# Splitting every second message tile of a graph sum into two rounded parts

### Which function is being tuned?

```python
def _graph_encoder(x, edge_index, edge_type, W_rel, W_root, b_rgcn, W_gcn, b_gcn):
    ...
    mean = agg.reshape(N_REL, n, -1) / jnp.maximum(cnt, 1.0).reshape(N_REL, n, 1)
    h1 = jnp.einsum('rni,rio->no', mean, W_rel) + x @ W_root + b_rgcn
    xw = h1 @ W_gcn
    ...
```

### What was edited?

In a ring of eight, the tiles 1, 3, 5 and 7 are now treated in another way; tiles 0, 2, 4 and 6 stay. ScalarE multiplies the gathered messages by their weights and rounds them to `mhi`. VectorE computes message times weight minus `mhi` into `mlo`. The matrix `hot1` of such a tile is a plain 0/1 one, without the weight, and TensorE multiplies it with `mhi` and with `mlo`, both in rounded float32. VectorE does the four subtractions of a round after building the matrices 5 and 7 and at the round's end, ahead of its second addition. ScalarE begins with this after it has split `wg`.

```diff
-            hotd = sb("hotd", [P, RING, P])
+            hotd = sb("hotd", [P, RING // 2, P])
+            hot1 = sb("hot1", [P, RING // 2, P], f32r)
+            mhi = sb("mhi", [P, RING // 2, DIM], f32r)
+            mlo = sb("mlo", [P, RING // 2, DIM], f32r)
...
                     split_weights_high(act, wg, wghi, s_wgh)
+                    groups = pairs(act)
+                    with act.Fori(0, GROUPS // 2) as i:
+                        with act.If(i * 2 < groups):
+                            for u in range(1, RING, 2):
+                                act.wait_ge(s_mg[u], i * 16 + 16)
+                                act.wait_ge(s_us, i * RING + (u + 1))
+                                nc.scalar.activation(mhi[:, u // 2, :], mg[:, u, :], ACT.Copy,
+                                                     scale=weight[:, ds(i * RING + u, 1)]).then_inc(s_mh, 1)
...
+                    def rest(i, u):
+                        dve.wait_ge(s_mh, i * (RING // 2) + (u // 2 + 1))
+                        v.scalar_tensor_tensor(mlo[:, u // 2, :], mg[:, u, :], weight[:, ds(i * RING + u, 1)],
+                                               mhi[:, u // 2, :].bitcast(f32), ALU.mult, ALU.subtract).then_inc(s_ml, 1)
...
                                 dve.wait_ge(s_us, t + 1)
-                                v.tensor_scalar(hotd[:, u, :], iota16[:, 0:P], etab[:, ds(t, 1), F_DLOC], weight[:, ds(t, 1)],
-                                                ALU.is_equal, ALU.mult).then_inc(s_hd, 1)
+                                if u % 2:
+                                    v.tensor_scalar(hot1[:, u // 2, :], iota16[:, 0:P], etab[:, ds(t, 1), F_DLOC], None,
+                                                    ALU.is_equal).then_inc(s_hd, 1)
+                                else:
+                                    v.tensor_scalar(hotd[:, u // 2, :], iota16[:, 0:P], etab[:, ds(t, 1), F_DLOC], weight[:, ds(t, 1)],
+                                                    ALU.is_equal, ALU.mult).then_inc(s_hd, 1)
+                                if u in (5, 7):
+                                    rest(i, u - 4)
                                 if u == GT - 1:
                                     with dve.If(i > 0):
                                         add(i * 2, i * RING + RING, i * 2 + 1, 1)
+                            rest(i, 5)
+                            rest(i, 7)
                             add(i * 2 + 1, i * RING + (RING + GT), i * 2 + 2, 0)
...
                                     pe.wait_ge(s_hd, i * RING + (u + 1))
-                                    pe.wait_ge(s_mg[u], i * 16 + 16)
-                                    for a, w in ((0, 512), (512, 256)):
-                                        last = nc.tensor.matmul(banks(2 * g, DIM)[:, a:a + w], hotd[:, u, :], mg[:, u, a:a + w],
-                                                                start=(q == 0), stop=(q == GT - 1))
+                                    if u % 2:
+                                        pe.wait_ge(s_ml, i * (RING // 2) + (u // 2 + 1))
+                                        parts = ((hot1, mhi, u // 2), (hot1, mlo, u // 2))
+                                    else:
+                                        pe.wait_ge(s_mg[u], i * 16 + 16)
+                                        parts = ((hotd, mg, u),)
+                                    for n, (h_, m_, at) in enumerate(parts):
+                                        for a, w in ((0, 512), (512, 256)):
+                                            last = nc.tensor.matmul(banks(2 * g, DIM)[:, a:a + w], h_[:, u // 2, :], m_[:, at, a:a + w],
+                                                                    start=(q == 0), stop=(q == GT - 1 and n == len(parts) - 1))
                                     last.then_inc(s_us, 1)
```

More of the change, by code:

```diff
@@ L1565, in gnn_kernel @@
             mg = sb("mg", [P, RING, DIM])
-            hotd = sb("hotd", [P, RING, P])
+            hotd = sb("hotd", [P, RING // 2, P])
+            hot1 = sb("hot1", [P, RING // 2, P], f32r)
+            mhi = sb("mhi", [P, RING // 2, DIM], f32r)
+            mlo = sb("mlo", [P, RING // 2, DIM], f32r)
+            s_mh, s_ml = sem("messages_high"), sem("messages_split")
             s_mg = [sem(f"messages_in{u}") for u in range(RING)]
```

### What does the profiler show before the change?

One profiled execution on the slowest core, in us unless ns is written; L12 is line 12 of the kernel. 1 busy time (PEld: TensorE's weight loads), 2 busy tenths in 40 slices (PEclk: granted clock), 3 DMA queues, 4 the chain that ended last, 5 costly groups with the idle time before them and its releaser, 6 DMA issues. The chain is left out here.

```text
span 2528.9 us, 45851 instructions
## 1 busy us (share of the span) xinstructions
PE 2287.2 (90%) x14080; PEld 1796.5 (71%) x14081; DVE 1414.9 (56%) x2060; ACT 680.0 (27%) x1007; POOL 700.7 (28%) x686
## 2 busy tenths in 40 slices
PE   6989895788779659699999999999999997999999
PEld 4756642677666325388888888888888884555878
DVE  8899898999737572234444444444444432433322
ACT  4277500455421041112322232222223210000210
POOL 0000000000028677304444444411111115776000
PEclk9999997899979879899999999999999998999999
DMA  3000010211131247235556556655655538887022
GB/s 115 2 1 0 24 42 22 74 62 62 60 87 43 115 146 311 95 130 175 187 193 218 190 183 207 211 192 182 218 197 187 192 138 305 301 293 273 1 67 78
DMA packets 135155, 352.66 MB, mean 139 GB/s; under 512 B 26765, under 2 KB 50370, under 8 KB 134968
## 3 DMA queue, kind: packets, MB, share of 16 engines
q1 hardware_dynamic: 78344, 171.17, 19.6%
q0 software_dynamic: 37168, 127.24, 15.5%
q10 hardware_dynamic: 19584, 53.49, 5.5%
HBM read 257.02 MB, written 94.81 MB: 139 GB/s over the span
## 5 line engine op out<-in xcount | busy, mean ns | idle before, releaser
L1523 PE MATMUL PS<-whi,ghi 128*128 (+1 forms) x1752 | 463.1, 345 | 0.0
L1523 PE MATMUL PS<-whi,glo 128*128 (+1 forms) x1752 | 451.4, 339 | 0.0
L1523 PE MATMUL PS<-wlo,ghi 128*128 (+1 forms) x1752 | 448.7, 337 | 0.0
L170 POOL DMA_INDIRECT slot_of<-slot_table,slot_at x176 | 196.6, 1117 | 796.0 <-DMA slot_table<-region_x 734.9
L1372 POOL DMA_INDIRECT region_h<-h_dram,rtab x137 | 151.7, 1107 | 615.0 <-PE PS L1509 607.3
L1407 ACT CAST ghi<-PS 128x768 fp32r<-128x768 f32 x147 | 117.7, 801 | 746.1 <-issue 363.3
L1523 PEld LDWEIGHTS PS<-wlo,ghi 128*128 128x128 f32 x1752 | 268.1, 188 | 39.7
L1523 PEld LDWEIGHTS PS<-whi,glo 128*128 128x128 f32 x1752 | 267.2, 188 | 38.3
L1523 PEld LDWEIGHTS PS<-whi,ghi 128*128 128x128 f32 x1752 | 268.3, 189 | 32.7
L1453 DVE TENSOR_TENSOR glo<-PS,ghi 128x768 fp32r<-128x768 f32 x147 | 140.8, 958 | 254.5 <-ACT ghi L1407 254.5
L1466 DVE COPY region_h<-PS 128x768 f32<-128x768 f32 x136 | 130.0, 956 | 238.2 <-PE PS L1523 234.7
(11 more groups left out here) (279 smaller groups left out, 2997.5 us busy)
## 6 DMA issues: line engine op xcount, KB each, us to landing
wraw<-in_L_gnn_W_rel_dram SPq DMA_DIRECT2D x34, 2304.0 KB
msg_dram<-region_h ACTq DMA_DIRECT2D x136, 384.0 KB
msg_dram<-CT SPq DMA_DIRECT2D x54, 384.0 KB
region_h<-uv_rows SPq DMA_DIRECT2D x10, 640.0 KB, 3.8
ct_dram<-CT SPq DMA_DIRECT2D x1, 6400.0 KB, 20.9
region_h<-ct_dram SPq DMA_DIRECT2D x10, 640.0 KB, 4.8
region_h<-m_rows SPq DMA_DIRECT2D x9, 640.0 KB, 5.5
region_p<-m_rows SPq DMA_DIRECT2D x8, 640.0 KB, 6.6
```

Source lines behind the costliest of these rows:

```text
L170: pool.indirect_dma_start(result[:, t:t + 1], None, table, bass.IndirectOffsetOnAxis(index[:, t:t + 1], 0)).then_inc(done[c % 2], 16)
L1523: last = nc.tensor.matmul(banks(2 + 2 * u, DIM)[:, a:a + w], g[:, u, k, :], w_[:, slot, k, a:a + w].rearrange("p o n -> p (o n)"), start=( ...
```

### What were the times without the change?

| what | value |
|---|---|
| profiled execution, its own time | 2530.72 us |
| its span, of the hardware profiler | 2528.9 us |
| message sums: first gather issued | 2099.7 us |
| first and last matmul start | 2106.6 and 2337.1 us |
| last gather issued | 2327.5 us |
| gather of one tile on GpSimd, mean of 176 | 961 ns |
| gather from issue to landing, median | 4.7 us |
| building one hotd (128x128) on VectorE, mean of 176 | 346 ns |
| adding one group, 128x768, PSUM and SBUF in, mean of 44 | 954 ns |
| TensorE from 2150 to 2200 us | 157 matmuls, busy 50.00 of 50.00 us, granted clock 1.00 |
| TensorE from 1900 to 1950 us, in the relations' products | 304 matmuls, busy 50.00 of 50.00 us, granted clock 1.00 |

### What did the forecast say?

TensorE bounds the message sums, gathers close behind; with the change, gathers at 1.41 us a tile end at 2351 us, plus 7.6 us gives 2359 instead of 2337.6, 21 us later: 2552 us, between 2524 and 2582.

### Faster or slower?

Change in run time: +1.1%.

With the change the kernel takes 2558.47 us, the median of 4 runs (2557.14 to 2561.99), against 2531.8 us for four runs of the kernel before (2528.84 to 2533.53): 26.7 us more. The ratio of the runs is 1.0109 with a 95% interval of 1.0091 to 1.0126 (1.0105 by the two medians). The profiled execution's own time is 2559.46 us, its span 2557.7 us.

What follows compares the result with a forecast made beforehand.

Steps and rivals of the forecast that it cites:

- Subtractions out of SBUF hold gathers up: Message-sum stage: four VectorE subtractions a round, both tensors in SBUF, some 0.95 us each, cost each gather about 0.16 us.
- A pace of 1.41 us a tile: Gathers in the message-sum stage: 1.25 us a tile plus about 0.16 us lost to subtractions, for 166 gathers.
- The hold at the start: Stage start: ScalarE not free until 2114.5 us, so tile 1 is used and the tenth gather issued at about 2117 us.
- The end of the stage: After the last gather: landing, weighting, subtracting and multiplying the last add about 7.6 us, ending at 2359 us.
- TensorE's saving is hidden behind the gathers alone: Message sums: a split tile needs 0.77 us of TensorE, not 1.29; the gathers' pace leaves 0.04 us a tile, 7 us.
- subtractions that block nobody: Other side: GpSimd not blocked, pace 1.25 us, stage ends near 2332 us, kernel about 2527 us; chance of faster 0.2.

### Why was the prediction right in its time and wrong in one step?

The prediction was 2552 us, slower by some 21 us; measured were 2558.5 us, 26.7 us more than before. The range held it, and the direction was right.

**The main cause.** The change takes the message sums from TensorE's pace to one set by two chains of nearly the same length: GpSimd's gathers, which VectorE's new subtractions hold up, and VectorE's order of work, which lets TensorE wait. The numbers: with the subtraction reading PSUM in place of the messages (which leaves them out of the low parts and keeps its length), the weights of the next stage split later and the low parts made earlier, all three at once, the kernel took 2535.9 us instead of 2558.5, 22.6 of the 26.7 us. Each edit alone gave 6.4, 4.4 and 2.1 us, the last not clear of the scatter; on top of the other two, the new order gave 11.0 us. The account that fits is that either chain, left alone, still holds the pace: with short gathers a round of eight tiles still took 10.38 us, and with the new order alone the gathers still took 1045 ns each. No share of the loss can therefore be given to one of them alone. Short gathers and the new order without the late split were not run together, so that the late split had no part in the 11.0 us is not shown.

A rival is TensorE's clock. From the first message matmul to the last the mean granted clock was 0.92 with the change and 0.99 before. But with short gathers and the late split it was 0.98, and the kernel took 2546.9 us; with the new order as well it was 0.96, and the kernel took 2535.9. So the clock does not decide the outcome; what part of the smaller gains came by way of it was not separated.

**Subtractions out of SBUF hold gathers up: right.** The mean gather went from 961 to 1060 ns; 53 of 176 took over 1.0 us, against 6 before, and 38 of these 53 ended 0.81 to 0.82 us after a subtraction did. With the same subtraction reading PSUM the mean was 957 ns. The kernel before, with nothing but such subtractions added, took 2565.0 us, against 2532.7 us without.

**A pace of 1.41 us a tile: right in sum, not in its parts.** From the tenth gather to the last it was 1.41 us (234.6 us for 166). The prediction had 1.25 us and 0.16 us of being held up. Measured were some 0.12 us of longer gathers (20.2 us in all, against 0.945 us for a free one; 2.8 us of this the kernel before had too) and 0.04 us of waits for buffers that TensorE freed late, which the prediction did not have. That the two came to the forecast sum is luck.

**The hold at the start: right.** The prediction had the tenth gather wait for TensorE's use of the second tile, which waits for ScalarE. ScalarE was not free before the weights were split, and the tenth gather was issued at 2119.8 us where 2117 was forecast. The stage itself began 2.1 us later than before, which no edit explains: among the kernels run, its first gather was issued between 2098.1 and 2103.0 us, with the same work ahead of it.

**The end of the stage: too short by 3 us.** From the last gather to the last matmul the trace has 10.5 us instead of 7.6 (9.7 in the kernel before). TensorE stood 1.91 us at the second tile of the last round, until 2356.5 us, and had the rest of the round to do from there, from 2356.98 to 2360.40 us at a granted clock of 0.50.

**TensorE's saving is hidden behind the gathers alone: this step failed.** The prediction looked at GpSimd's own pace of 1.25 us a tile as the only thing behind TensorE, and so said that with subtractions that block nobody the kernel would take about 2527 us. With gathers as short as before it took 2552.1 us, and with the hold at the start removed as well 2546.9. TensorE did need less: 8.0 us for a round of eight tiles instead of 10.32. But the low part of the second tile (tile 1) stood behind the addition of the round before, which waits for TensorE's last tile, and behind two matrices. TensorE was idle for 2.03 us there, and the round was 10.38 us long. VectorE's order, walked through one round by the durations that the trace before already had, shows such a wait: the addition (0.95 us), two matrices (0.35 us each) and the subtraction (estimated at 0.95 us) are 2.6 us, in which TensorE has one tile of 1.29 us to do, so it waits for some 1.3 us. With the change it waited 1.34 to 2.03 us there in 20 of the 22 rounds.

**What the change could have brought.** With nothing else in the way, the gathers' own 1.25 us a tile against TensorE's 1.29 leave 7 us in 176 tiles. With all three edits, some 10 us of GpSimd's waits were left, and the time was 0.05 to 0.25% above that of the kernel before.

### What carries over to other kernels?

Before work is taken off the bounding engine, look up the pace of the next one when nothing holds it: here 1.25 us a tile for issuing gathers against 1.29, so lighter matmuls on every second tile were worth 7 us at most. When the relieved work goes to another engine, walk one round through that engine's program order, and ask what each new result stands behind; an addition that waits for the last tile of a round must not stand ahead of what the next round's second tile needs. And when an edit that removes a shown cost gives back only a third of it, look for a second chain of the same length, and remove both in one run.

### What did the runs show of the hardware that was not expected?

- A gather that begins while a 128x768 subtraction of two SBUF tensors runs is held until 0.81 to 0.83 us after that subtraction's end. In the kernel with the change this was so of 42 of the 45 gathers that began with more than 0.13 us of it left; the other three had begun in its first 0.1 us and took 0.95 us. The same operation with one tensor in PSUM (1012 ns mean against 1016) held none.
- Where more subtractions follow without a gap, a gather can be held through all of them, but need not be. In the kernel before with subtractions added, 13 gathers that began some 0.69 us into the first of three took 2.99 to 3.00 us each, and four that began at the same place in such a first one took 1.14 us each, 0.82 us past its end. What decides is not shown.
- The granted clock fell with TensorE's waits. With the change it was 0.50 before and after the idle time of 6.36 us at the start, where four matmul records of one float32 tile took 2.50 us, and it fell to 0.50 seven more times in the stage, each time in or just after a wait of 1.91 to 5.06 us; in the kernel before it stayed at 1.00 from 2109.5 us to the stage's end. From 2100 to 2150 us it was 0.75 with the change and 0.90 before, from first to last message matmul 0.92 and 0.99.
